# A bias column computed as the 129th column of the product that turns the weights

**Profiler page.** How to read it: one execution, slowest core, us unless ns; L and a number is a source line. 1 busy time by engine, 2 the same in 40 slices (tenths; PEclk the granted TensorE clock), 3 DMA queues, 4 the chain that set the end, 5 groups by cost and what they waited for, 6 DMA issues and landing times.

```text
span 1067.7 us, 19276 instructions
## 1 busy us (share of the span) xinstructions
PE 1015.9 (95%) x6248; PEld 875.5 (82%) x6248; DVE 755.6 (71%) x1720; ACT 544.7 (51%) x1488; POOL 187.1 (18%) x270
## 2 busy tenths in 40 slices
PE   7877999999999999999999998999999999999998
PEld 5755567777899888888999987999678888888887
DVE  6676878896888755478888878888384655655454
ACT  4566655532555565567676754666533333333222
POOL 3222210100111142244111110232240010000000
PEclk9698999999999999999999999999899999999999
DMA  7601010001411000000000004434031121121221
GB/s 238 176 13 43 1 13 1 5 15 30 139 60 59 31 12 2 1 1 2 1 0 0 2 1 114 122 116 122 25 104 50 61 79 48 65 77 62 64 72 30
DMA packets 50531, 54.86 MB, mean 51 GB/s; under 512 B 19427, under 2 KB 37677, under 8 KB 49690
## 3 DMA queue, kind: packets, MB, share of 16 engines
q1 hardware_dynamic: 49950, 53.46, 17.1%
q10 hardware_dynamic: 512, 0.52, 0.2%
HBM read 37.84 MB, written 2.58 MB: 38 GB/s over the span
## 4 chain that ended last, share of the span: by engine, by line
PE 49%; DVE 3%; ACT 2%; DMA 1%; issue 0%; PEldq 0%; DVEq 0%; SPq 0%; PEld 0%; ACTq 0%
PE psum L2334 17%; PE psum L2345 9%; PE psum L1606 5%; PE psum L1582 5%; PE psum L1383 3%; PE psum L403 2%; PE psum L1371 2%; PE psum L1592 2%; PE psum L1623 1%; PE psum L1311 1%; PE psum L1362 1%; ACT work L1679 1%; PE psum L2289 0%; DMA zq<-xT_lo 0%; DVE work L1493 0%
## 5 line engine op out<-in xcount | busy, mean ns | idle before, releaser
L328 POOL TENSOR_TENSOR rstd<-ve,mhalf 128x1 f32<-128x1 f32 x114 | 73.6, 646 | 535.5 <-DVE ve L323 535.4
L414 ACT COPY work<-psum 128x256 f32<-128x256 f32 (+2 forms) x241 | 99.4, 437 | 129.3 <-PE psum L403 127.4
L403 PE MATMUL psum<-ident,work 128*128 128x128 f32 (+2 forms) x596 | 99.7, 281 | 6.7 <-DVE work L1539 3.3
L2416 ACT CAST h_hi<-work 128x512 fp32r<-128x512 f32 x68 | 42.2, 621 | 122.7 <-DVE work L2487 95.5
L2477 DVE TENSOR_TENSOR work<-psum,work 128x512 f32<-128x512 f32 x68 | 46.9, 690 | 74.5 <-ACT work L2408 74.3
L2334 PE MATMUL psum<-x_hi,ew_hi 128*128 128x512 f32 (+1 forms) x272 | 87.3, 402 | 0.3
L403 PEld LDWEIGHTS psum<-ident,work 128*128 128x128 f32 (+2 forms) x596 | 70.3, 147 | 19.6 <-DVE work L1539 4.6
L2334 PE MATMUL psum<-x_lo,ew_hi 128*128 128x512 f32 (+1 forms) x272 | 85.4, 395 | 0.0
L2334 PE MATMUL psum<-x_hi,ew_lo 128*128 128x512 f32 (+1 forms) x272 | 84.9, 393 | 0.0
L1679 ACT ACTIVATE work<-psum,small 128x77 f32<-128x77 f32 x256 | 80.4, 348 | 3.8 <-DVE small L1716 3.0
L1845 PE MATMUL psum<-early,work 128*128 128x352 f32 x256 | 80.4, 468 | 1.4 <-ACT zone L643 0.9
(11 more groups left out here) (295 smaller groups left out, 2629.6 us busy)
## 6 DMA issues: line engine op xcount, KB each, us to landing
work<-expert_shares SPq DMA_DIRECT2D x64, 256.0 KB, 3.2
zq<-qT_hi SPq DMA_DIRECT2D x64, 128.0 KB, 3.1
early<-in_experts_in SPq DMA_DIRECT2D x17, 384.0 KB, 3.4
zq<-xT_lo SPq DMA_DIRECT2D x32, 128.0 KB, 2.9
early<-in_W_in SPq DMA_DIRECT2D x2, 1024.0 KB, 5.5
x<-in_x_in SPq DMA_DIRECT2D x3, 512.0 KB, 7.3
out_x<-x SPq DMA_DIRECT2D x3, 512.0 KB, 4.3
early<-in_Wk SPq DMA_DIRECT2D x1, 1024.0 KB, 6.3
```

The source lines that it names most:

```text
L328: pool.tensor_tensor(rstd[:, slot:slot + 1], ve[:, slot:slot + 1], mhalf[:, 0:1], ALU.pow).then_inc(s["rstd_ready"], 1)
L403: last = pe.transpose(dst[0:rows, at:at + n], src, ident[0:n, 0:n])
L414: act.copy(dst, src).then_inc(s["tr_copied"], 1)
```

**Timings so far.**

| what | value |
|---|---|
| time, median of 3 runs | 1064.04 us (1062.49 to 1064.47) |
| the profiled execution's own time | 1069.46 us |
| its span in the profile | 1067.7 us |
| TensorE (PE) busy, whole span | 1015.9 us, 95% |
| VectorE (DVE), ScalarE (ACT), GpSimd (POOL) busy | 755.6, 544.7, 187.1 us |
| mean granted TensorE clock, whole span | 0.974 of full |
| first stage, 38 to 60 us: PE busy | 19.88 of 22 us |
| first stage, 38 to 60 us: DVE, ACT busy | 12.35, 12.80 of 22 us |

**Computes.**

```python
def _L2_xattn_ref(x, context, ln_gamma, ln_beta, w_q, w_kv, w_out, b_out, gate):
    xn = _layernorm(x, ln_gamma, ln_beta)
    q = (xn @ w_q).reshape(B, SQ, NUM_HEADS, DIM_HEAD)
    kv = context @ w_kv
    ...
    scores = jnp.einsum('bqhd,bkhd->bhqk', q * SCALE, k)
```

**Change tried.** The unit of bias columns, its copy and the scaling of the weights in place are removed. VectorE builds, per half k of the 256 rows, a 128x128 diagonal matrix of 0.125 * gamma, laid side by side with the bias vector's two columns: diagonal 0, column 0, column 1, diagonal 1. Each turning unit is now two float32 products with the raw weights as the stationary operand and 129 columns of that matrix as the moving one; both add into PSUM column 128, which so holds the bias. ScalarE copies that column to SBUF, waits for its own copy, and then takes the 256 turned columns with the bias added.

```diff
-        def query_column(pe, dst):
-            b = scratch[2]
-            for t in range(8):
-                for k in range(KD):
-                    last = pe.matmul(dst[:, t:t + 1], b["Wq"][:, k, t * P:(t + 1) * P], b["qvec"][:, k:k + 1],
-                                     start=k == 0, stop=k == KD - 1)
-            return last
+        def turn_wide_queries(pe, dst, t):
+            w, rhs = scratch[2]["Wq"], scratch[2]["diag"]
+            for k, (a, z) in enumerate(((0, P + 1), (P, 2 * P + 1))):
+                last = pe.matmul(dst[:, a:z], w[:, k, t * P:(t + 1) * P], rhs[:, a + k:z + k], start=k == 0,
+                                 stop=k == KD - 1, skip_group_check=True)
             return last
-        def turn_wide_queries(pe, dst, t):
-            for k in range(KD):
-                last = pe.transpose(dst[:, k * P:(k + 1) * P], scratch[2]["Wq"][:, k, t * P:(t + 1) * P], ident[:])
-            return last
+        def take_turned(act, src, t):
+            column = scratch[2]["qcol"][:, t:t + 1]
+            act.copy(column, src[:, P:P + 1]).then_inc(set_s["column"], 1)
+            act.wait_ge(set_s["column"], t + 1)
+            return act.activation(scratch[2]["WqT"][:, t, :].rearrange("p (k c) -> p k c", k=KD),
+                                  src[:, 0:2 * (P + 1)].rearrange("p (k c) -> p k c", k=KD)[:, :, 0:P],
+                                  ACT.Identity, bias=column)
...
         def prepare_queries(dve):
             b = scratch[2]
-            link(dve, dve.scalar_tensor_tensor(b["qvec"], b["gsc"], -1.0 / D, b["beta"], ALU.mult, ALU.add))
-            dve.tensor_scalar(b["qvec"], b["qvec"], 0.125, None, ALU.mult)
-            dve.tensor_scalar(b["gsc"], b["gsc"], 0.125, None, ALU.mult).then_inc(set_s["prep"], 1)
+            column = b["diag"][:, P:P + KD]
+            link(dve, dve.scalar_tensor_tensor(column, b["gsc"], -1.0 / D, b["beta"], ALU.mult, ALU.add))
+            dve.tensor_scalar(column, column, 0.125, None, ALU.mult)
+            for k, at in enumerate((0, P + KD)):
+                last = dve.tensor_scalar(b["diag"][:, at:at + P], ident[:], b["gsc"][:, k:k + 1], 0.125, ALU.mult,
+                                         ALU.mult)
+            last.then_inc(set_s["prep"], 1)
...
                 if t == 6:
                     pe.wait_ge(ld["wq2"], 16 * 3)
                     pe.wait_ge(set_s["prep"], 2)
-                    unit(query_column)
-                if t == 8:
-                    pe.wait_ge(set_s["wq_scaled"], KD)
...
-                if t == 6:
-                    unit(lambda act, src: act.copy(b["qcol"], src[:, 0:8]))
-                    act.wait_ge(set_s["read"], un.n)
-                if t in (6, 7):
-                    k = t - 6
-                    act.activation(b["Wq"][:, k, :], b["Wq"][:, k, :], ACT.Identity,
-                                   scale=b["gsc"][:, k:k + 1]).then_inc(set_s["wq_scaled"], 1)
                 if t in (8, 9, 10):
                     for j in range(3 * t - 24, min(8, 3 * t - 21)):
-                        unit(lambda act, src, j: act.activation(b["WqT"][:, j, :], src[:, 0:D], ACT.Identity,
-                                                                bias=b["qcol"][:, j:j + 1]), j)
+                        unit(take_turned, j)
```

More of the change, by code:

```diff
@@ L294, in flamingo @@
         FRONT = ("stat_ready", "rstd_ready", "xn_ready", "tr_filled", "tr_copied")
-        set_s = stage_sems("setup", "filled", "read", "prep", "wq_scaled", "key_hi", "key_lo", "kz_zero", "scalar_chain", "vp_zero")
+        set_s = stage_sems("setup", "filled", "read", "prep", "column", "key_hi", "key_lo", "kz_zero", "scalar_chain", "vp_zero")
         q_s = stage_sems("fp4w", "m_ready", "r_ready", "ready", "misc", "amax", "gw", "tables")
@@ L488, in put @@
                                    "Wv": ((KD, n * P), P), "KB": ((B, H * SK), P),
-                                   "beta": ((KD,), P), "gsc": ((KD,), P), "qvec": ((KD,), P), "qcol": ((n,), P),
+                                   "beta": ((KD,), P), "gsc": ((KD,), P), "qcol": ((n,), P),
                                    "bv": ((n * P,), SK), "v": ((B, n * P), SK),
@@ L500, in setup_layout @@
             put(3, ("vp",), zone2, at)
-            put(2, ("beta", "gsc", "qvec", "qcol"), zone2, at)
+            put(2, ("beta", "gsc", "qcol"), zone2, at)
             put(3, ("WqT", "Wk", "bv"), work, [ffn0_end])
@@ L527, in flamingo @@
         scratch[1]["bv"] = carve(work, at, (D,), F32, SK)
+        scratch[2]["diag"] = carve(work, at, (KD * (P + 1),))
         brest = carve(work, aux, (NB * D,), F32, 64)
@@ L973, in flamingo @@
         VALUES = {14: 1, 15: 4, 16: 3}
-        TURNED_UNITS = 5 + 8 + 1 + 8 + 4
+        TURNED_UNITS = 5 + 8 + 8 + 4
         GATE_UP_UNITS = TURNED_UNITS + FOLDS[10] + FOLDS[11] + 2
-        START_UNITS = 5 + 8 + 1 + 8 + 16 + 8 + 6 + 3
+        START_UNITS = 5 + 8 + 8 + 16 + 8 + 6 + 3
         LAST_STEP = T
```

**Outcome.** The edit saved 0.68% of the run time.

The changed kernel takes 1057.11 us in the median of six runs (1056.42 to 1060.08 us in the five that are compared), the kernel before 1064.47 us (1062.49 to 1067.88). The ratio is 0.9932 with a 95% interval of 0.9915 to 0.9949, so the change makes the kernel 7.4 us faster by the medians. In a later set, with twelve more runs, the ratio was 0.9950 (0.9929 to 0.9971), which is 5.3 us. Runs in a slower state of the clock, such as one of the six of the changed kernel at 1076.48 us and a mean granted clock of 0.968, are left out of the ratios and their intervals.

The account below looks back on a forecast made before the run. The prediction took TensorE to end last around the change in the first stage, with ScalarE then taking over as limit. From 1064 us it took 3 us for the block and 2 us for the clock: 1059 us, range 1055 to 1062.5.

Parts of the forecast that it names:

- The block is on the path: First stage, softmax loop: TensorE ends last around the change, so removing the sixteen one-column products takes 5.3 us from its queue.
- The clock is the second gain: First stage: without the thin products TensorE stays on wide ones and the 13 us at half clock shorten, worth 2 us.
- What comes in its place: Turning units: float32 products add 1.8 us on TensorE, eight one-column copies with waits 2.0 us on ScalarE, which becomes the limit.
- The 3 us that were kept: First stage: TensorE's and ScalarE's additions overlap, so 3 us of the block's 5.3 us remain as gain.
- The gain reaches the end: After the block: loads are over by then, so the gain reaches the first stage's end and later stages only shift.

**Why the prediction was right, and where a step of it was off.**

The forecast was 1059 us, 5 us faster, and the kernel took 1057.1 us (7.4 us faster) in one set of runs and 1059.5 us (5.3 us faster) in another. The main cause is the removal of the block of sixteen one-column products. Leaving out that block alone, with everything else of the kernel before kept, gave a ratio of 0.9924; putting it back into the changed kernel gave 0.9999.

- **The block is on the path.** Forecast: TensorE ends last there, so the 5.3 us that the block holds it count. The path is right, the price is not the block's alone: 5.3 us is its time mostly at half clock. Put back into the changed kernel, its 32 records (two for each float32 product, each with a load of 128 columns of weights) took 3.70 us mostly at full clock. There twenty records start within 2.12 us, 0.11 us apart. The Trainium skill (TensorE: Matmul & The Clock Gate, section LDWEIGHTS) puts a load at P / 1.2 ns for P weight columns, by estimate 107 ns for 128; the distance in the trace is near it. With 176 columns in place of one the same 32 records took 4.85 us at full clock, 0.15 us apart: one column costs three quarters of 176.
- **The clock is the second gain.** Forecast: without the thin products the clock stays up, worth 2 us. Right in size, and in kind in the traces of the changed kernel, whose clock is 1.00 where the block was. The clock fell to half in the block in both traces that hold it, and stayed low until 50 to 54 us. With 176 columns per product, and a block 1.15 us longer, it stayed at 1.00; the stage then ended 3.3 us earlier, counted from the block's start, and the whole run was 3.4 us shorter by the medians, 2.2 us by the ratios. But it also fell, for 3.4 us, in the kernel that merely lacks the block, so the thin products are not the only thing that brings it down, and what does is not shown.
- **What comes in its place.** Forecast: 1.8 us on TensorE and 2.0 us on ScalarE take 2.3 of the 5.3 us back, and ScalarE takes over as the limit. The sizes on the engines are near: a turning unit takes 0.58 us on TensorE against 0.34 us for two transposes before at full clock, 1.9 us for eight, and a copy with its wait 0.18 us on ScalarE, 1.5 us for eight. The limit is wrong: VectorE takes over. From 38 to 60 us it is busy for 18.99 of 22 us, ScalarE for 17.21, and VectorE waits for no other engine from 38 to 58.8 us. So the copies fill waits of ScalarE. Without them ScalarE started the same instruction at 45.98 us instead of 45.94, after waiting 0.62 us for VectorE instead of 0.24, and the kernel took 1059.6 us against 1059.5. In the kernel before less its block, which keeps the transposes and scalings, the work from the end of the products with 154 columns, which precede the block, to a group of six transposes behind the turning took 18.24 us, 3.4 of them at half clock; in the changed kernel it took 17.97. The ratios of these two, 0.9924 against 0.9932 and 0.9950, cannot tell a price of 0 from one of 2 us, so what the diagonal products cost the end is not shown.
- **The 3 us that were kept.** The number is near, and this is luck. The block with 176 columns, 4.85 us at full clock, made the work behind the turning only 3.4 us later; a part of the remainder went into waits of TensorE, which is idle for 1.66 us in that stretch of the changed kernel and for 0.64 us with that block put in. By the ratios that block costs 3 to 5 us (0.9978 against 0.9950 and 0.9932), with intervals as wide as that. So what takes from the 5.3 us is, as far as the traces show, the half clock inside it and the waits that take its place, where the forecast named the new work.
- **The gain reaches the end.** Forecast: the loads are over and later stages only shift. Right: 9.5 us at the end of the first stage in the two traces, 9.4 us at the start of the fifth. That the spans differ by 12.5 us comes from the clock near the end of the program in a long execution of before (0.93 against 0.98 in 100 us of the same work), not from the change.

What stays open is how much of the 7.4 us of the first set, against 5.3 us of the second, belongs to the chip or to chance in the clock; the intervals overlap. How the gain divides between the block's own time and the clock is known only to a microsecond or two, from one trace of each kernel.

**What to carry to other kernels.**

A product with one moving column is not a small product: here its records lay 0.11 us apart, those with 129 columns 0.145 us and those with 176 columns 0.15 us. By an estimate from the last two, one more column on a product whose weights are loaded anyway costs less than 0.001 us. When a block leaves a queue, ask which engine sets the pace then: work that is added to another engine is paid only where that engine is the one, and time that is taken away is gained only until the next engine's chain is reached. Here that was VectorE and not ScalarE. Price a block at the clock that its replacement will see, and read the granted clock of the stretch behind it too, since a share of busy time of 1.00 stood beside either level.

**What the runs showed of the hardware that was not expected.**

In the block of one-column products and in the same block with 176 columns TensorE is shown busy for 2.00 of 2.00 us, and its weight load as well; at the end of the one the clock went to 0.50 for 6.8 us and behind the other it stayed at 1.00. Making sixteen products 176 times as wide, with results that nobody reads, shortened the kernel that holds them by 2 to 3 us.

A wait of TensorE does not settle it either. In the kernel that only lacks the block the clock fell behind a wait of 1.06 us, with TensorE busy for 1.04 of 2 us; in the changed kernel without the copies TensorE waited 1.07 us and was busy for 0.97 of 2 us, and the clock stayed at 1.00:

```profile
46.00:48.00 2.00, 0.97 (x6) 0.92 (x7) 1.79 (x6) 1.92 (x5) 0.78 (x1) 1.00 0.44 49
```

Executions of one and the same kernel differ by more than the change, and the mean clock goes along: 23 runs of the kernel before on one chip took 1061.8 to 1070.5 us, at mean granted clocks from 0.988 down to 0.974.
